# Wide SBUF buffers placed at multiples of 128 bytes, and three filler products left out, in a transformer layer on one core

## The edit

The order of the buffers in SBUF changes. Those whose row in a partition is a multiple of 128 bytes come first; `o_sb` and `w_x`, whose rows are not, and the small ones follow, and a new buffer `to_line` of 64 bytes, which nothing reads or writes, fills up ahead of the shared part. There `w_mean` goes last. No buffer changes its size, and no instruction but the clock products is added or dropped: `keep_clock(6)` becomes `keep_clock(3)`.

```diff
+
         x_sb = sb("x_sb", [P, B * NT, C])
         w_hi = sb("w_hi", [P, WK, HID], F32R)
         w_lo = sb("w_lo", [P, WK, HID], F32R)
-        scales = sb("scales", [P, 4, KC])
-        s_down_col = sb("s_down_col", [P, 1])
         ident = sb("ident", [P, P])
         mask_own = sb("mask_own", [P, BANK], BF16)
         row_max_t = sb("row_max_t", [Q, P])
+        xn2 = sb("xn2", [P, GT, C])
+        xt_hi = sb("xt_hi", [P, 1, BANK], F32R)
+        xt_lo = sb("xt_lo", [P, 1, BANK], F32R)
+
+        xn = [sb(f"xa{i}", [P, NT, C]) for i in range(3)]
+        probs = sb("probs", [P, probs_cols])
+        yt_sb = sb("yt_sb", [P, T])
+        w_x = sb("w_x", [P, C + 1])
+        o_sb = [sb(f"o_sb{p}", [P, NT, C + 1]) for p in range(2)]
+        scales = sb("scales", [P, 4, KC])
+        s_down_col = sb("s_down_col", [P, 1])
         ones = sb("ones", [P, 2])
...
         minus_half = sb("minus_half", [P, NT])
-        o_sb = [sb(f"o_sb{p}", [P, NT, C + 1]) for p in range(2)]
-        xn2 = sb("xn2", [P, GT, C])
-        xt_hi = sb("xt_hi", [P, 1, BANK], F32R)
-        xt_lo = sb("xt_lo", [P, 1, BANK], F32R)
-
-        xn = [sb(f"xa{i}", [P, NT, C]) for i in range(3)]
-        probs = sb("probs", [P, probs_cols])
-        yt_sb = sb("yt_sb", [P, T])
-        w_x = sb("w_x", [P, C + 1])
+        sb("to_line", [P, 16])
...
             b_o_pad = sb("b_o_pad", [P, P], F32, one)
-            w_mean = sb("w_mean", [P, 1], F32, one)
             neg = sb("neg", [P, P], F32R, one)
...
             row_max = sb("row_max", [P, 2, Q], F32, one)
+            w_mean = sb("w_mean", [P, 1], F32, one)
...
-            keep_clock(6)
+            keep_clock(3)
             pe.wait_ge(xn_dve_ready, 1)
             transpose_x(0, 0)
             pe.wait_ge(xn_dve_ready, 2)
             transpose_x(0, 1)
```

## What the kernel has to compute

```python
def layer(x):
    n = layernorm(x)
    latent = n @ W_basis.T                       # 128 -> 64
    att = softmax(causal(latent @ latent.T / 8)) # queries and keys are the same latents
    o = att @ (n @ W_v.T + b_v) @ W_o.T + b_o
    x = x + layernorm(o)
    m = layernorm(x)
    h = silu(m @ w1.T * s1) * (m @ w2.T * s2)    # 128 -> 512, ternary weights
    h = gelu(h @ h1.T * sh1)                     # 512 -> 512
    h = gelu(h @ h2.T * sh2)                     # 512 -> 512
    return x + layernorm(h @ w3.T * s3)          # 512 -> 128
```

## The kernel as it stood

| what | value |
|---|---|
| median of three runs | 504.04 us |
| the profiled execution, its own time | 504.44 us |
| span of its trace | 502.7 us |
| TensorE busy | 491.7 us, 98% |
| VectorE busy | 416.9 us, 83% |
| ScalarE busy | 413.1 us, 82% |
| mean granted TensorE clock | 0.996 |
| chain of waits: TensorE | 87% of the span |
| of that, line 1623 into `ps_h` | 45% of the span |

### One profiled run, no edit

One profiled execution on the slowest core, in us unless ns is written; L12 is line 12 of the kernel. 1 busy time (PEld: TensorE's weight loads), 2 busy tenths in 40 slices (PEclk: granted clock), 3 DMA queues, 4 the chain that ended last, 5 costly groups with the idle time before them and its releaser, 6 DMA issues.

```text
span 502.7 us, 7649 instructions
## 1 busy us (share of the span) xinstructions
PE 491.7 (98%) x2224; PEld 381.6 (76%) x2224; DVE 416.9 (83%) x1218; ACT 413.1 (82%) x733; POOL 145.1 (29%) x162
## 2 busy tenths in 40 slices
PE   7899999999999999999999999999999999999995
PEld 5566676776676678888888888888888888888885
DVE  6888989989977579769779798797897977977866
ACT  5977778678656798989989889899898898998974
POOL 6445265265273002001231231212312212121022
PEclk9999999999999999999999999999999999999998
DMA  6840000000000001121230211202302112022012
GB/s 171 280 118 16 1 0 2 2 1 1 2 0 1 1 2 35 34 63 38 67 106 21 83 64 61 84 22 82 104 21 83 61 56 92 21 83 63 22 42 65
DMA packets 37530, 26.02 MB, mean 52 GB/s; under 512 B 1873, under 2 KB 32642, under 8 KB 37506
## 3 DMA queue, kind: packets, MB, share of 16 engines
q1 hardware_dynamic: 37234, 25.60, 16.2%
q10 hardware_dynamic: 272, 0.13, 0.1%
HBM read 14.43 MB, written 11.27 MB: 51 GB/s over the span
## 4 chain that ended last, share of the span: by engine, by line
PE 87%; DMA 4%; DVE 4%; ACT 3%; POOL 1%; issue 1%; SPq 1%; POOLq 0%; DVEq 0%; ACTq 0%
PE ps_h L1623 45%; PE ps_yt L1410 11%; PE ps_y L1623 5%; PE ps_u L1623 5%; PE ps_g L1623 4%; PE ps_max L1367 3%; PE ps_s L1392 3%; PE ps_s L1394 3%; DMA w_raw<-w_mlp_t_dram 2%; PE ps_prep L1342 2%; PE ps_prep L1423 2%; PE ps_t L1623 1%; PE ps_prep L1337 1%; DMA x_sb<-x_dram 1%; PE ps_max L1423 1%
## 5 line engine op out<-in xcount | busy, mean ns | idle before, releaser
L1623 PE MATMUL ps_h<-h_hi,w_hi 128*128 128x512 f32 (+1 forms) x520 | 199.2, 385 | 0.0
L1623 PE MATMUL ps_h<-h_lo,w_hi 128*128 128x512 f32 (+1 forms) x520 | 198.7, 384 | 0.0
L1623 PEld LDWEIGHTS ps_h<-h_hi,w_hi 128*128 128x128 f32 x520 | 97.7, 188 | 20.3 <-ACT h_full L725 0.2
L1623 PEld LDWEIGHTS ps_h<-h_lo,w_hi 128*128 128x128 f32 x520 | 97.7, 188 | 20.1
L473 POOL TENSOR_TENSOR ln_rstd<-ln_var,minus_half 128x8 f32<-128x8 f32 (+2 forms) x20 | 28.4, 1419 | 174.1 <-DVE ln_var L294 172.5
L1076 DVE SCALAR_TENSOR_TENSOR h_full<-ps_u,scales,gate 128x512 f32<-128x512 f32 x64 | 46.4, 746 | 35.9 <-ACT gate L714 35.9
L1410 PE MATMUL ps_yt<-probs,xa 128*128 128x512 f32 (+1 forms) x192 | 74.7, 492 | 0.1
L725 ACT ACTIVATE h_full<-ps_h,scales 128x512 f32<-128x512 f32 x64 | 44.1, 688 | 23.3 <-PE ps_h L1623 11.2
L584 ACT ACTIVATE probs<-ps_s 128x512 f32<-128x512 f32 (+1 forms) x96 | 45.2, 493 | 21.7 <-PE ps_s L1394 21.1
L1087 DVE TENSOR_TENSOR h_lo<-h_full,h_hi 128x512 fp32r<-128x512 f32 x64 | 46.1, 737 | 16.8 <-ACT h_hi L730 16.7
L523 POOL TENSOR_TENSOR x_sb<-x_sb,y_ln 128x512 f32 (+1 forms) x13 | 33.7, 2593 | 79.8 <-DVE y_ln L1106 79.8
(11 more groups left out here) (164 smaller groups left out, 936.0 us busy)
## 6 DMA issues: line engine op xcount, KB each, us to landing
x_sb<-x_dram SPq DMA_DIRECT2D x7, 512.0 KB, 3.9
y_rows<-y_blocks SPq DMA_DIRECT2D x14, 256.0 KB, 2.0
y_tok<-y_rows SPq DMA_DIRECT2D x14, 256.0 KB, 2.8
out_dram<-x_sb SPq DMA_DIRECT2D x14, 256.0 KB, 2.3
x_rows<-x_blocks SPq DMA_DIRECT2D x13, 256.0 KB, 2.0
xt_raw<-x_rows SPq DMA_DIRECT2D x13, 256.0 KB, 3.1
w_raw<-w_mlp_t_dram SPq DMA_DIRECT2D x1, 2816.0 KB, 12.4
out_dram<-x_sb SPq DMA_DIRECT2D x4, 128.0 KB, 2.1
```

The costliest lines, as they stand in the source:

```text
L1623: ins = pe.matmul(bank, w[:, chunk, cols], h[:, k, :], start=(k == 0 and n == 0), stop=(k == len(weights) - 1 and n == len(passes) - 1))
```

## Measured

Slower: a run takes 0.6% more time than it did.

The changed kernel took 507.09 us (median of four runs, 506.95 to 507.46), the kernel before beside it 504.03 us. The ratio is 1.006, with a 95% interval of 1.0043 to 1.0078. The profiled execution has a span of 505.7 us, against 502.7 us.

What follows compares the result with a forecast made beforehand. TensorE was taken to bound the kernel from the second batch on. 504.04 - 0.1 us gave about 503.9 us, leaned to 503.7 us for conflicts that placement might ease; range 499.8 to 504.9 us, 8 chances in 10.

Steps and rivals of the forecast that it cites:

- TensorE bounds the MLP, only its own pace can shorten it: From the second batch on, TensorE waits for nothing in the MLP: 437 matmuls in 100 us, one every 0.229 us.
- The three filler products left out are worth 0 to -0.3 us: Kernel start: first four transpositions some 0.3 us sooner, the next four still at 8.40 us; likeliest gain -0.1 us.
- The excess over 213 ns grows with the columns, isn't a cost of the start address, so no change of pace: MLP matmuls: 16 ns over at 512 columns, 113 ns measured at 256 against 123 ns for one misplaced access at each start.
- The new placement may make conflicts worse by 1 ns a matmul, about 505.5 us: MLP: worse conflicts with other engines' accesses, 1.4 us per ns over some 1,400 matmuls; all slower outcomes had 0.16.
- The better place of xt_hi and xt_lo: These tiles move from 32 bytes past a multiple of 128 onto one; a faster read of moving columns would pay.

## Afterwards

### Why the prediction was wrong

The prediction was 503.7 us, with a range of 499.8 to 504.9 us; the kernel took 507.09 us, against 504.03 us before. The main cause of the 3.06 us: the new order put the MLP's h tiles 64 bytes further from the weights than they had been, 128 past a multiple of 256 bytes in place of 64. A pair of 512-column matmuls in the second and third layers then takes 466.2 ns in place of 457.7 ns, a step of the MLP (88 matmuls for 512 tokens) 20.46 us in place of 20.21 us, and 14 steps are 3.47 us. In the profiled executions the stretch ahead of them was 0.68 us shorter and the end 0.2 us longer, which leaves 3.0 us. With the 64-byte filler buffer to_line taken out of the changed kernel, and nothing else, it took 503.9 us beside 503.95 us for the kernel before. With such a buffer added to the kernel before, ahead of the MLP's tiles, that took 508.68 us beside 504.16 us. With the buffer moved ahead of the weights, so that they moved and the h tiles didn't, the changed kernel took 503.26 us beside 503.99 us.

**"TensorE bounds the MLP, only its own pace can shorten it": right.** It was also the only thing that could lengthen it. TensorE had 100.00 us of work in the 100 us from 300 to 400 us in both kernels, 437 matmuls and then 431, at a granted clock of 1.00. The change in pace went to the end of the kernel unhindered.

**"The three filler products left out are worth 0 to -0.3 us": right in the result, not in every step.** Three products fewer, alone, gave 504.04 us beside 504.16 us, ratio 1.000 (0.9991 to 1.001), and the clock stayed at 1.00. The first transpositions moved from 7.56 to 7.12 us in that run. The second, which were to stay at 8.40 us, came at 8.06 us, since VectorE's tiles for them were being written from 7.15 us in place of 7.49 us. VectorE waits there for GpSimd's reciprocal root, which began at 6.03 in place of 6.27 us. That is no doing of the filler: with all six products and all buffers moved by 128 bytes the root began at 5.92 us, and in the changed kernel with the MLP's tiles 64 bytes further, which has three, at 6.29 us.

**"The excess over 213 ns grows with the columns, isn't a cost of the start address, so no change of pace": this step failed.** The pitch of a 512-column matmul, the time from one start to the next, was 229 ns, and 512 columns / 2.4 GHz are 213 ns, so 16 ns are the excess. The prediction took a place in memory to act as one misplaced access at a matmul's start, and to be ruled out if the excess was proportional to the columns. Both halves were weak. The 113 ns for 256 columns came from one stretch of seven intervals. Later ones in the same trace, with tiles of the same names, are at (489.28 - 486.81) / 21 = 117.6 ns. That lies between a fixed excess (107 + 16 = 123 ns) and one proportional to the columns (107 + 8 = 115 ns) and decides for neither. Timeline of TensorE, kernel before:

```profile
486.81 0.28 PE L1623 MATMUL ps_h<-h_lo,w_hi 128*128 128x256 f32 x1
...
489.28 0.28 PE L1623 MATMUL ps_h<-h_hi,w_hi 128*128 128x256 f32 x1
```

And even an excess that is spread over the columns can hang on where a buffer lies: it did, on the distance between two buffers, which the prediction didn't look at. It counted only how far each buffer starts behind a multiple of 128 bytes. Moving all buffers of the kernel before 128 bytes further changed nothing (503.85 us). The 512-column pairs of the second and third layers are 457.6 to 458.3 ns in six kernels with a distance of 64 modulo 256 bytes and 465.5 to 466.7 ns in four with 128 or 192, wherever the tiles lie.

**"The new placement may make conflicts worse by 1 ns a matmul, about 505.5 us": right that placement can cost, too small in size.** This was the way to the slower side that the prediction named, and it gave all slower outcomes 0.16. It was 252 ns / 88 = 2.9 ns a matmul over the step. The conflicts that it had in mind were those with other engines' accesses. What the time followed is the distance between two buffers that TensorE itself reads. The better place of xt_hi and xt_lo did pay, 232.6 to 230.2 ns a matmul in the first layer. But they are 16 of 88 matmuls, 0.04 us a step, and the h tiles are 64.

The Trainium skill, page "SBUF — State Buffer", section "Who interferes with whom", counts two independent read ports for TensorE, one for the moving operand and one for the loads of weights, and says "PE and ACT never wait on anyone". By that rule neither of the two reads would slow the other, wherever their buffers lie. The runs here don't fit it easily: the pair's 458 or 466 ns went with the distance between exactly these two operands. That placement changes the pace is measured, and the measurement decides; that the two ports are what it acts through is not shown.

What stays open: the runs show that a distance decides, and that 64 modulo 256 between weights and h tiles is good, 128 and 192 bad, for 512 columns of float32r streaming while a 128-column weight tile is loaded. That the two reads get into each other's way is the obvious reading, and only argued: no run took the weight loads away. That it is the weights and not a buffer moved along with them is shown only as far as that TensorE reads nothing else in these layers. The addresses alone don't settle it: the distance from xt_hi to the h tiles, for one, is 32 or 64 modulo 256 in the six quick kernels and 96, 128 or 192 in the four slow ones. No h tile was put at a distance of 0, where xt_hi does well. Matmuls of 256 columns don't follow the same numbers: over the same 21 intervals they took 117.6 ns in the kernel before and 118.1 ns in the changed one without to_line (distance 64), 118.6 ns in the changed kernel (128), and 113.8 ns in the changed kernel with the MLP's tiles 64 bytes further (192), where 512 columns are slow.

### What to carry to other kernels

Where TensorE is busy all the time, a shift of 64 bytes in a buffer that it streams can be worth 0.6 to 0.9% of the kernel, as it was here. What counted was not whether the buffer is aligned but its distance, as far as the runs can tell, from the weights that are loaded meanwhile. After any change to the list of buffers, compare the pitch of the long matmul runs over pairs or whole steps. If it grew at an equal granted clock, try padding of 64, 128 and 192 bytes between weights and streamed columns, each by itself. Do it for each width of matmul, as 512 and 256 columns liked different distances.

### What the runs showed of the hardware

- Back-to-back float32r matmuls of 512 columns start every 229 ns or every 233 ns on average at the same granted clock of 1.00, by the distance of streamed columns and weights modulo 256 bytes (64, or 128 and 192). Both are above 512 columns / 2.4 GHz = 213 ns.
- Matmuls of 256 columns start every 113.8 ns at a distance of 192, where 512 columns are slow, and every 117.6 to 118.6 ns at 64 and 128.
- At the longer pace the extra time can fall evenly on both matmuls of a pair (233.3 and 233.3 ns), or on the first (237 and 229 ns) or on the second alone (229 and 238 ns). The last two had the same addresses for weights and h tiles. Within one execution the rhythm can change from step to step: two of 14 steps of the changed kernel were even, and six of 14 in the one with all buffers 64 bytes further.
- The pace is steady within a step: in the one from 281.93 us of the changed kernel 31 of 32 pairs of the second and third layers took 466 or 467 ns, with VectorE busy 84% and ScalarE 89% of the time.
